# Two cross-attention layers on one core: MLP in four groups of two pairs, orders and PSUM banks laid out anew

## The diff under test

The first group of four pairs is cut into two groups of two, so that `fc` has 32 steps of 256 columns in place of 8 of 512 and 16 of 256. All engine lists are put in a new order and all PSUM banks are given out anew: on TensorE the first `fc` now stands behind the scores of pair 6 (it stood behind those of pair 4), `quad(7)` stands ahead of the scores of pair 0 and `quad(8)` ahead of those of pair 1 (both stood behind those of pair 3). On VectorE `mask_rows`, which waits for the mask's DMA, stands ahead of `energy_max(4, 0)`, where it stood ahead of `energy_max(2, 0)`. The broadcast of the two biases is issued by GpSimd behind the first `scale_u`; the second load of the context goes from ScalarE's queue to SyncE's; and a few idle matmuls of one result that nobody reads are put around `gx` of pair 0. Other arithmetic is not touched.

```diff
-        GROUPS = [(0, 4, 0), (4, 2, 0), (6, 2, 2)]
-        U_BANK = [(0, 3), (4, 6), (4, 6), (3, 5), (2, 4), (4, 0), (0, 2), (1, 5)]
...
+        GROUPS = [(0, 2, 0), (2, 2, 2), (4, 2, 0), (6, 2, 2)]
...
+        PROJECT_BANK = [0, 7, 6, 7, 5, 4, 4, 5]
 
...
             load_once(sp, "w_qk", wqk, wqk_loaded)
             load_once(sp, "w_t", wt0, wt_loaded)
             load_once(sp, "w_v", wv0, wv0_loaded)
+            load_swapped(sp, 1)
             load_pairs(sp, "x", rows, x_loaded, 2)
             load_swapped(sp, 2)
             load_weight(sp, "k_w", wk, "k")
...
-            load_biases(); x_plus_bias(0); x_plus_bias(1); scale_u(0, 0); scale_u(0, 1); scale_u(1, 0)
-            scale_u(1, 1); weight_low("v"); weight_low("k"); scale_u(2, 0); scale_u(2, 1); x1_inverse_std(0)
-            low_part(0); x_plus_bias(2); scale_u(3, 0); x_plus_bias(3); x1_inverse_std(1); x1_plus_bias(0)
...
+            x_plus_bias(0); x_plus_bias(1); scale_u(0, 0); scale_u(0, 1); load_biases(); scale_u(1, 0)
+            scale_u(1, 1); weight_low("v"); scale_u(2, 0); x_plus_bias(2); scale_u(2, 1); weight_low("k")
+            x1_inverse_std(0); scale_u(3, 0); scale_u(3, 1); x1_inverse_std(1); low_part(0); low_part(1)
+            x_plus_bias(3); x1_plus_bias(0); x1_plus_bias(1); x_plus_bias(4); scale_u(4, 0); scale_u(4, 1)
...
             load_swapped(act, 0)
             load_pairs(act, "x", rows, x_loaded, 1)
-            load_swapped(act, 1)
 
             def identity(dst, src, bias, scale, done):
                 act.activation(dst, src, ACT.Identity, bias=bias, scale=scale).then_inc(S[done], 1)
...
                                   ALU.add).then_inc(S["out_ready"], 1)
 
 
-            evict_gram(); evict_wt(); evict_gx(0); evict_wtv(); evict_vec0(); energy_max(0, 0); energy_max(0, 1)
-            evict_wtbv(); evict_gx(1); evict_u(0); rowsum_inv(0, 0); rowsum_inv(0, 1); ctx_low(0, 0)
-            energy_max(1, 0); evict_u(1); evict_gx(2); energy_max(1, 1); weight_high("k"); rowsum_inv(1, 0)
-            weight_high("v"); mask_rows(); rowsum_inv(1, 1); energy_max(2, 0); mix_normed(0); evict_gx(3)
-            relu_in(0); energy_max(2, 1); rowsum_inv(2, 0); evict_u(2); ctx_low(0, 1); residual(0)
-            rowsum_inv(2, 1); high_part(0); x1_mean_var(0); evict_u(3); evict_gx(4); energy_max(3, 0)
-            energy_max(3, 1); mix_normed(1); relu_in(1); rowsum_inv(3, 0); x1_norm(0); residual(1); high_part(1)
...
-            scores_shifted(7, 0); scores_shifted(7, 1); sum_of_probs(7, 0); sum_of_probs(7, 1); result(2)
-            inverse_of_sum(7, 0); inverse_of_sum(7, 1); result(3); hidden(6); hidden_mean_var(6); split_high(8)
+            evict_gram(); evict_vec0(); evict_wt(); evict_gx(0); evict_wtv(); energy_max(0, 0); energy_max(0, 1)
+            evict_gx(1); evict_wtbv(); rowsum_inv(0, 0); evict_u(0); rowsum_inv(0, 1); ctx_low(0, 0)
+            energy_max(1, 0); evict_gx(2); energy_max(1, 1); evict_u(1); rowsum_inv(1, 0); weight_high("k")
+            weight_high("v"); rowsum_inv(1, 1); mix_normed(0); energy_max(2, 0); evict_gx(3); energy_max(2, 1)
+            relu_in(0); rowsum_inv(2, 0); evict_u(2); residual(0); x1_mean_var(0); rowsum_inv(2, 1)
+            ctx_low(0, 1); mix_normed(1); energy_max(3, 0); relu_in(1); energy_max(3, 1); evict_u(3); x1_norm(0)
+            rowsum_inv(3, 0); evict_gx(4); rowsum_inv(3, 1); residual(1); x1_mean_var(1); mix_normed(2)
+            evict_vec(); high_part(0); key_biases(); x1_norm(1); mask_rows(); high_part(1); energy_max(4, 0)
+            relu_in(2); mix_normed(3); energy_max(4, 1); rowsum_inv(4, 0); residual(2); evict_u(4)
+            x1_mean_var(2); rowsum_inv(4, 1); evict_gx(5); high_part(2); high_part(3); energy_max(5, 0)
...
             def nudge(k):
                 for _ in range(k):
                     mm(psum[:, WARM, 0:P], ones[:].bitcast(BF16)[:, 0:P], ones[:].bitcast(BF16)[:, 0:P])
+
+            def idle_tile(bank_, e, c, cols):
+                mm(psum[rows_of(c), bank_, 0:cols], ones[rows_of(e), 0:C],
+                   ones[rows_of(e), 0:cols] if cols <= P else ones[rows_of(e), :].unsqueeze(1).broadcast_to([C, cols // P, P]))
+
+            def fill(k):
+                for _ in range(k):
+                    for e in range(2):
+                        idle_tile(WARM, e, e, P)
+                        idle_tile(SETUP_GRAM, e, 1 - e, P)
 
             def make_gram():
...
                              ident[0:L0_BV, 0:L0_BV]).then_inc(vec_turned, 1)
 
-            def make_gx(n):
+            def make_gx(n, filled=False):
                 if n == 0:
                     pe.wait_ge(gram_ready, 1)
                 landed(pe, x_loaded, n)
                 for e in range(2):
+                    if filled:
+                        idle_tile(WARM, e, e, D)
                     ins = mm(psum[rows_of(1 - e), GX_BANK[n], 0:D], gram[rows_of(e), :], rows[rows_of(e), n, :])
                 ins.then_inc(S["gx_made"], 1)
 
...
 
-            keep_warm(4); nudge(2); make_gram(); nudge(3); turn_wt(); make_gx(0); make_wtv()
-            pe.wait_ge(gram_ready, 1); turn_vec0(); nudge(2); energy(0); pe.wait_ge(bv_ready, 1); make_wtbv()
-            quad(1); turn_ctx(0, 0); wait(pe, "u_ready", 1); wait(pe, "gx_ready", 2); quad(2)
-            wait(pe, "ctx_lo", 1); mix(0); wait(pe, "gx_ready", 3); wait(pe, "u_ready", 2); quad(3)
...
-            turn_probs(3, 1); wait(pe, "hidden_ready", 3); wait(pe, "energy_exp", 28); quad(8)
-            wait(pe, "hidf_ready", 4); wtx(6); wait(pe, "probst_ready", 8); wtx(7); heads(3)
-            wait(pe, "keys_ready", 8); mix(6); wait(pe, "u_ready", 8); turn_x1(4); cproj(3)
-            wait(pe, "energy_exp", 32); turn_x1(5); turn_hidden(2); wait(pe, "hidden_ready", 4)
-            make_queries(2, 0); make_queries(2, 1); wait(pe, "queries_ready", 5); turn_hidden(3)
-            wait(pe, "relu_in", 7); scores(4); mix(7); fc(0); turn_x1(6); wait(pe, "scores_shifted", 10); fc(1)
-            wait(pe, "x1t_ready", 14); fc(2); wait(pe, "relu_in", 8); fc(3); wait(pe, "gelu_ready", 1)
...
+            keep_warm(4); nudge(2); make_gram(); nudge(3); pe.wait_ge(gram_ready, 1); turn_vec0(); turn_wt()
+            make_gx(0, True); make_wtv(); fill(2); energy(0); pe.wait_ge(bv_ready, 1); make_wtbv(); quad(1)
+            turn_ctx(0, 0); wait(pe, "u_ready", 1); wait(pe, "gx_ready", 2); quad(2); wait(pe, "ctx_lo", 1)
+            mix(0); wait(pe, "u_ready", 2); wait(pe, "gx_ready", 3); quad(3); wait(pe, "energy_exp", 8)
+            turn_ctx(0, 1); turn_ctx(1, 0); wait(pe, "mix_normed", 1); mix(1); wait(pe, "energy_exp", 12)
+            wait(pe, "u_ready", 3); wait(pe, "relu_in", 1); wait(pe, "gx_ready", 4); quad(4)
+            wait(pe, "ctx_lo", 2); mix(2); wait(pe, "mix_normed", 2); make_keys(0, 0); wait(pe, "gx_ready", 5)
+            wait(pe, "u_ready", 4); wait(pe, "relu_in", 2); turn_x1(0); turn_vec(); wait(pe, "energy_exp", 16)
...
+            wait(pe, "scores_shifted", 2); wait(pe, "queries_ready", 4); quad(8); wtx(6); wtx(7); turn_x1(4)
+            wait(pe, "u_ready", 8); wait(pe, "relu_in", 6); turn_probs(0, 0); make_keys(1, 0)
+            wait(pe, "x1t_ready", 10); turn_probs(0, 1); wait(pe, "energy_exp", 32); make_keys(1, 1)
+            wait(pe, "keys_ready", 6); wait(pe, "probst_ready", 1); wait(pe, "mix_normed", 7); scores(1)
+            heads(0); wait(pe, "relu_in", 7); mix(7); wait(pe, "heads_ready", 2); turn_x1(5)
+            wait(pe, "keys_ready", 8); cproj(0); wait(pe, "scores_shifted", 4); scores(2); make_queries(2, 0)
...
+            wait(pe, "scores_shifted", 12); scores(6); turn_probs(4, 0); cproj(3); wait(pe, "probst_ready", 9)
+            turn_probs(4, 1); fc(0); wait(pe, "probst_ready", 10); fc(1); wait(pe, "scores_shifted", 14)
+            turn_probs(5, 0); fc(2); heads(4); turn_probs(5, 1); wait(pe, "gelu_ready", 2); fc(3)
...
+            fc(17); wait(pe, "hidf_ready", 16); fc(18); wait(pe, "gelu_ready", 18); fc(19); fc(20)
+            wait(pe, "gelu_ready", 19); fc(21); wait(pe, "gelu_ready", 20); fc(22); fc(23)
+            wait(pe, "gelu_ready", 22); fc(24); fc(25); wait(pe, "gelu_ready", 23); fc(26)
+            wait(pe, "gelu_ready", 24); fc(27); wait(pe, "gelu_ready", 25); fc(28); wait(pe, "gelu_ready", 26)
+            project(4); wait(pe, "gelu_ready", 29); project(5); wait(pe, "out_ready", 5); fc(29)
+            wait(pe, "out_ready", 6); fc(30); wait(pe, "gelu_ready", 30); fc(31); wait(pe, "gelu_ready", 31)
+            project(6); wait(pe, "gelu_ready", 32); project(7)
```

More of the change, by code:

```diff
@@ L208, in xattn_two_layers @@
         WTX_LAG = 3
-        GROUPS = [(0, 4, 0), (4, 2, 0), (6, 2, 2)]
-        GX_BANK, WTX_BANK, MIX_BANK = [0, 0, 4, 4, 3, 2, 4, 0], [6, 5, 4, 0, 2, 5, 7, 2], [5, 0, 1, 7, 1, 3, 3, 1]
-        U_BANK = [(0, 3), (4, 6), (4, 6), (3, 5), (2, 4), (4, 0), (0, 2), (1, 5)]
[L212 to L219, removed]
+        GROUPS = [(0, 2, 0), (2, 2, 2), (4, 2, 0), (6, 2, 2)]
```

(122 more changed lines are left out.)

103 lines of the change are left out of this document (removed).

## The program it belongs to

```python
# layer 0, on x and y = ctx, each of shape (16, 64, 256); o, c = 64 channels, n, m = 256
x_q = einsum('oc,bcn->bno', w_qk, y); x_k = einsum('oc,bcn->bon', w_qk, x)
x_v = einsum('oc,bcn->bon', w_v, x) + b_v
attention = softmax(x_q @ x_k, axis=-1)
attention = attention / (1e-07 + attention.sum(axis=1, keepdims=True))
x_r = einsum('bcn,bnm->bcm', x_v, attention)
x = x + relu(einsum('oc,bcn->bon', w_t, x - x_r) + b_t)
# layer 1, D = 256, 16 heads of 16, inner width 1024
q = layer_norm(x) @ q_w + q_b; k = ctx @ k_w + k_b; v = ctx @ v_w + v_b
hidden = x + softmax(q k^T / 4) v @ cproj_w + cproj_b
out = hidden + gelu_tanh(layer_norm2(hidden) @ fc_w + fc_b) @ proj_w + proj_b
```

## Baseline

| | |
|---|---|
| time, median of 3 (lowest to highest) | 150.52 us (149.47 to 151.67) |
| profiled execution | 151.4 us, with a span of 149.3 us |
| mean granted TensorE clock | 0.989 |
| PE busy | 139.3 us (93%), 1639 matmuls |
| VectorE busy | 105.6 us (71%) |
| ScalarE busy | 102.2 us (68%) |
| GpSimd busy | 84.7 us (57%) |
| chain that ended last | PE 53%, POOL 10%, issue 9%, SPq 8%, DVE 7%, ACT 6%, DMA 4% |

### Its profile

How to read it: one execution, slowest core, us unless ns; L and a number is a source line. 1 busy time by engine, 2 the same in 40 slices (tenths; PEclk the granted TensorE clock), 3 DMA queues, 4 the chain that set the end, 5 groups by cost and what they waited for, 6 DMA issues and landing times.

```text
span 149.3 us, 4359 instructions
## 1 busy us (share of the span) xinstructions
PE 139.3 (93%) x1639; PEld 108.8 (73%) x1639; DVE 105.6 (71%) x268; ACT 102.2 (68%) x246; POOL 84.7 (57%) x143
## 2 busy tenths in 40 slices
PE   7999939998997999999797999899999999999993
PEld 6655525665866778777465687577999998999992
DVE  1355466987999979999746888948978337825921
ACT  0857634579978877989989695989656498443600
POOL 7603259699887695899899874060547713440000
PEclk9999977999999999999999999999999999999999
DMA  3889930200205022000000000000011110011001
GB/s 85 216 156 234 267 117 0 69 10 4 72 0 140 5 75 70 0 4 2 4 2 0 4 0 0 4 0 0 4 35 40 37 35 0 4 35 37 4 22 49
DMA packets 6681, 6.89 MB, mean 46 GB/s; under 512 B 943, under 2 KB 6085, under 8 KB 6661
## 3 DMA queue, kind: packets, MB, share of 16 engines
q1 hardware_dynamic: 5892, 5.83, 14.4%
q0 software_dynamic: 160, 0.26, 1.5%
q10 hardware_dynamic: 608, 0.52, 1.4%
HBM read 5.57 MB, written 1.05 MB: 44 GB/s over the span
## 4 chain that ended last, share of the span: by engine, by line
PE 53%; POOL 10%; issue 9%; SPq 8%; DVE 7%; ACT 6%; DMA 4%; DVEq 0%; POOLq 0%; ACTq 0%
PE psum L805 48%; DMA mask<-in_mask_BxS_bf_dram 4%; PE psum L981 3%; POOL us L345 3%; POOL probs L373 3%; SPq L255 2%; SPq L238 2%; SPq L248 1%; ACT probs L492 1%; SPq L241 1%; ACT x1T L413 1%; DVE nmax L642 1%; POOL x_rstd_t L316 1%; ACT hidf L413 1%; SPq L244 1%
## 5 line engine op out<-in xcount | busy, mean ns | idle before, releaser
L373 POOL TENSOR_TENSOR probs<-probs,pinv 128x512 f32<-128x512 f32 x16 | 17.2, 1088 | 13.7 <-DVE pinv L703 13.7
L345 POOL TENSOR_SCALAR us<-uext,rinv 128x128 f32<-128x128 f32 x32 | 14.1, 455 | 12.5 <-DVE rinv L647 12.0
L805 PE MATMUL psum<-att,us 128*64 128x256 f32 x128 | 17.1, 413 | 3.8 <-POOL us L345 3.8
L464 ACT ACTIVATE att<-psum,nmax 128x256 f32<-128x256 f32 x32 | 14.9, 486 | 8.0 <-DVE nmax L642 7.8
L529 ACT ACTIVATE ys<-psum,vec 128x256 f32<-128x256 f32 (+1 forms) x24 | 13.1, 550 | 7.9 <-PE psum L805 5.0
L805 PE MATMUL psum<-wpj_hi,ff_hi 128*128 128x256 f32 x64 | 18.3, 286 | 0.0
L805 PE MATMUL psum<-wpj_lo,ff_hi 128*128 128x256 f32 x64 | 17.8, 278 | 0.0
L805 PE MATMUL psum<-wpj_hi,ff_lo 128*128 128x256 f32 x64 | 17.8, 278 | 0.0
L805 PE MATMUL psum<-hidT_hi,wfc_hi 128*128 128x256 f32 (+1 forms) x48 | 16.6, 345 | 0.4 <-ACT x1T L413 0.4
L805 PEld LDWEIGHTS psum<-att,us 128*64 128x64 f32 x128 | 9.5, 147 | 9.5 <-issue 3.2
L805 PE MATMUL psum<-hidT_hi,wfc_lo 128*128 128x256 f32 (+1 forms) x48 | 15.2, 317 | 0.0
(11 more groups left out here) (124 smaller groups left out, 382.0 us busy)
## 6 DMA issues: line engine op xcount, KB each, us to landing
wstage<-in_L_xattn_fc_w_dram SPq DMA_DIRECT2D x4, 256.0 KB, 4.8
wstage<-in_L_xattn_proj_w_dram SPq DMA_DIRECT2D x4, 256.0 KB, 3.4
out_dram<-rows SPq DMA_DIRECT2D x8, 128.0 KB, 1.7
ys<-in_ctx_dram SPq DMA_DIRECT2D x2, 256.0 KB, 9.9
rows<-in_x_dram SPq DMA_DIRECT2D x1, 512.0 KB, 10.7
rows<-in_x_dram ACTq DMA_DIRECT2D x2, 128.0 KB, 2.5
ys<-in_ctx_dram ACTq DMA_DIRECT2D x4, 64.0 KB, 2.9
rows<-in_x_dram SPq DMA_DIRECT2D x1, 256.0 KB, 3.7
```

What stands on the lines that cost most here:

```text
L345: pool.tensor_scalar(us[:, n % 2, e, j, :], uext[:, n % 2, j, e * C:e * C + P], rinv[:, n % 2, e, j:j + 1], 1.0, ALU.mult, ALU.mult).then_ ...
L373: pool.tensor_tensor(half, half, pinv[:, n % 2, HEAD_HALVES[i]].unsqueeze(2).broadcast_to([P, H // 2, C]), ALU.mult).then_inc(S["probs_rea ...
L464: act.activation(att[:, n % 2, e, j, :], halfbank(ENERGY_BANK[n][e], j), ACT.Exp, bias=nmax[:, n % 2, e, j:j + 1], accum_out=rsum[:, n % 2 ...
L805: return pe.matmul(dst, lhsT, rhs, start=start, stop=stop)
```

## A guess before measuring

The prediction took TensorE to bound the kernel, busy 139.3 of 149.3 us. Its terms summed as 150.5 - 4 + 1.4 - 1 = 146.9 us, taken as 147.3 us, with a range of 144.5 to 150.3 us.

## Timing with the edit

The kernel now needs 3.2% less time.

The changed kernel takes 146.05 us (median of 4, 145.45 to 146.29), the kernel before beside it 151.09 us (149.47 to 151.67): ratio 0.9677 with a 95% interval of 0.9588 to 0.9766, so about 5 us less. The ratio sets aside executions of the kernel before that are well above its fastest, and here many of those are the ones with a lowered clock, which is part of the effect; so medians of all executions are given beside it throughout.

A forecast was written before the change was run, and what follows sets the result against it.

The forecast's parts named there:

- that wait and the half clock together: VectorE's early wait for the mask's DMA: 2 us or more of idle TensorE plus 1.7 us at half speed, about 4 us gained.
- the whole order moves forward: Behind the early mask wait: as all engines were idle there, the whole order behind it should move forward.
- the later step: VectorE's list: the mask's conversion comes some twenty-five steps later, when the mask has landed, removing the 3.07 us wait.
- 0.4 us off the gain: Kernel start: some early gain may meet the x and context loads, so 147.3 us was taken, not 146.9.
- cutting the first MLP group: First `fc` steps on TensorE: 48 matmuls of 512 columns become two of 256 each, costing about 1.4 us.
- holes closed by the new order: TensorE's holes, such as 0.77 us idle between 75 and 80 us: the new order closes some, counted as 1 us gained.
- The feared opposite: Ahead of the first `fc`: softmax of pairs 4, 5, 6 on VectorE delays TensorE, about 152 us; slower by over 2%: 0.09.

## Looking back

### Why the prediction was right, and where a term was off

**The main cause.** VectorE works through a fixed list, and in it the conversion of the mask stood ahead of the reciprocals that GpSimd, and behind it TensorE, needed next; the mask's DMA landed only at 19.8 us. VectorE stood 3.07 us, TensorE stood 2.55 us behind it, and then ran three microseconds at a granted clock of 0.50. With that one step moved and nothing else changed, the kernel took 146.71 us against 151.06, 4.35 of the 5 us that the full change brings. With the step in its old place and only the loads changed, so that the wait shrank to 0.25 us, it took 147.06 us against 150.9.

**The sum.** The prediction took about 4 us for that wait and the half clock together, 2 us or a little more for the pause and 1.7 for the clock. TensorE's pause was 2.55 us, and 4.35 and 3.8 us of time were measured with the wait removed in the two ways, so this term and its mechanism were right. The parts can be told apart as well: of 13 executions of the kernel before on one chip, the four with a mean clock of 1.00 take 149.4 us on average, and the eight at a clock near 1.00 with the loads changed take 146.9, so 2.5 us went without any half clock. That all engines were idle, so that the whole order moves forward, was right too. With the loads alone changed, where the start was as slow as before, the products behind the pause started 2.9 us earlier and the first matmul of the scores 4.5 us earlier (36.9 against 41.4 us).

**What luck did to the traces.** With the mask's step alone moved, the first scores started 4.6 us earlier, but that trace isn't proof by itself. Its matmuls had come to full pace by 6 us, and not near 14 us as in the kernel before, and it was 2.8 us ahead before the mask mattered; it then lost time again to a wait of 1.97 us for the `fc` weights on VectorE and a pause of 1.49 us on TensorE. How much of the 4.35 us in the medians is such a start isn't settled, as only one execution of each kernel has a timeline.

**What it took for fixed.** It named only the later step as the cure. The change brings a second one: with the bias broadcasts issued later and the second context load on the other queue, and the mask's step in its old place, the mask was there at 16.8 us and the kernel took 147.06 us against 150.9. The two cures overlap. Putting the step back early in the changed kernel costs only 1.0 us (147.04 us), as the wait is then 1.75 us, TensorE's pause 1.00 us, and the clock stays up. The prediction also took 0.4 us off the gain, since the x and context loads might be late; in the changed kernel they came sooner (the 512 KB load of x landed in 6.2 us, not 10.7, and the 256 KB loads of the context in 5.1, not 9.9).

**The term that was mis-sized.** The prediction charged 1.4 us for cutting the first MLP group: 48 matmuls of 512 columns at 0.21 us against two of 256 at 0.24 together. The 0.21 came from dividing a 5 us stretch by all 24 matmuls in it, two of which are 128-column transposes. Read from start to start, a matmul of 512 columns takes 0.230 us and one of 256 takes 0.118, so the cut costs about 0.3 us; the kernel with only this cut added took 146.11 us against 146.32 without it. Without the 1.1 us too much the sum would have been 145.8 us and the forecast, 0.4 above it, 146.2; the measured time is 146.05.

**The new body.** The prediction counted 1 us for holes closed by the new order. With late mask, new loads and new first steps but the old body and the old groups, the kernel took 146.32 us; the full change took 146.05 us. TensorE's busy time from 20 to 100 us did rise, from 75.10 us in the kernel before and 76.23 us with late mask, new loads, new first steps and the old body, to 77.65 us, but what the body is worth by itself, some tenths of a microsecond or nothing, isn't settled. That the sum came so near the measured time is in part luck: this 1 us of gain, of which no run shows more than some tenths, and the 1.1 us too much for the cut cancel. The feared opposite, softmax steps that hold TensorE up ahead of the first `fc`, left a trace (from 70 to 80 us VectorE is busy for 9.45 us and TensorE for 8.63, against 7.08 and 8.95 with the old body), and cost nothing that the time shows.

**The first steps.** Put into the kernel before by themselves they changed nothing (151.33 us against 151.06): the last weight cast ran 1.4 us earlier, and VectorE then waited 5.19 us for the mask in place of 3.07, TensorE 4.79 us behind it in place of 2.55. A gain ahead of a wait for a DMA is lost in the wait.

### What to carry to other kernels

In an engine with an in-order list, a small step that needs a late DMA and feeds nothing soon belongs behind the steps that others wait for; here it could stand at 27.2 us and still be 9.6 us ahead of its first reader. Look in the waits for the one where all engines are idle at once, and price the clock that falls behind it too. Such a wait also hides everything that is won ahead of it, so remove it before judging early steps, and look for a second cure in the same change (an earlier landing) before giving the whole gain to the first. Before two traces are set against each other, see whether they were level just ahead of the edited step. Take the pace of a matmul from the starts of neighbours of one shape, and not from a stretch divided by its count.

### What the runs showed of the hardware

**What a pause of TensorE cost beside itself.** Of 13 executions of the kernel before on one chip, four show a mean clock of 1.00 and take 149.4 us on average, nine show 0.976 to 0.989 and take 151.8 us: one kernel, and some 2.3 us between them. Whether the pause was shorter too in the four isn't known, as none of them has a timeline. Behind TensorE's pauses of 2.55 us (the kernel before) and 4.79 us (the same with the changed first steps) the clock fell to 0.50; behind pauses of 1.49 us (the mask's step alone moved) and 1.00 us (the changed kernel with that step put back early) it stayed at 1.00.

**Slow matmuls under a granted clock of 1.00.** At the start the matmuls take a longer time though the profile's clock says 1.00: 631 ns for 64x256, and 376 ns later. That is the ratio of the half clock, as matmuls of 128x256 went from 379 to 634 ns where the kernel before was granted 0.50. When it ends varies between executions of the same steps. Two kernels that are the same up to the first `fc` (the one with late mask, new loads and new first steps, and the same with the first MLP group cut), the energies of pair 0, durations in ns as min/median/max:

```profile
L805 PE MATMUL psum<-gx,ys x16: 376/399/631, 6.6 to 7.7; 64*64 64x256 f32 x16
```

```profile
L805 PE MATMUL psum<-gx,ys x16: 631/631/631, 6.6 to 8.1; 64*64 64x256 f32 x16
```

The second profiled execution took 147.47 us, the first 145.39, and the first scores stood 1.9 us later in it (37.7 against 35.8 us). In the kernel before the same form still took 631 ns between 12.5 and 14 us, with TensorE busy in all of that time and a granted clock of 1.00; in the kernel that differs from it only in the later place of the mask's step it took 376 ns from 6.0 us on. The Trainium skill, TensorE: Matmul & The Clock Gate, "Part 1: The HAM clock gate", says that the point at which a kernel's matmuls become fast differs from run to run, and that the clock events in a trace have been seen to be unreliable on trn2; both agree with these lines. The page puts that difference at half a microsecond either way for a loop of one matmul; here it was several microseconds. The durations are the surer reading at a kernel's start.

**Loads that land sooner with the same bytes.** The 256 KB of key weights landed in 8.9 us with the bias broadcasts issued at the start and in 3.6 us with the loads alone changed (3.3 us in the changed kernel). Which of the two edits to the loads does it, the broadcasts or the queue of the second context load, wasn't tried.
